# Loads of the first expert weights issued from ScalarE's queue, three tiles ahead

### What does this kernel compute?

```python
x = x + attention(layernorm(x))          # x is 4 x 1024 x 128, f32
n = layernorm(x)
expert_id = argmax(n @ wr + br)          # 8 experts, one for each token
h = gelu(n @ w1[e] + b1[e])              # 128 -> 512
y = h @ w2[e] + b2[e]                    # 512 -> 128
out = x + y                              # of each token's own expert
```

### Which lines change?

The load of `up` moves from SyncE's program to ScalarE's, where the one for tile t + 3 stands at the head of the step in which tile t's `x_t` is copied; the first three stand before all steps. SyncE keeps the load of rows. `steps`, which all engines use, now writes out the last turn too.

```diff
+    AHEAD = 3
...
-            with eng.Fori(2, TURNS) as turn:
+            with eng.Fori(2, TURNS - 1) as turn:
                 for s in range(BUFS):
                     step(turn, s)
+            for s in range(BUFS):
+                step(TURNS - 1, s)
             for s in range(DOWN):
                 step(TURNS, s)
...
                     sp.dma_start(row_in[p][:], sorted_rows[bass.ds(first, P), :]).then_inc(in_loaded[p], 16)
-                    e = expert_of(sp, t)
-                    if beyond(t, BUFS):
-
-                        sp.wait_ge(h_ready, t - BUFS + 1)
-                    sp.dma_start(up[p][:], w1[bass.ds(e, 1)].rearrange("o h f -> (o h) f")).then_inc(up_loaded[p], 16)
...
         @block.scalar
         def _(act):
+            def load_up(t, p):
+
+                e = expert_of(act, t)
+                if beyond(t, BUFS):
+
+                    act.wait_ge(h_ready, t - BUFS + 1)
+                act.dma_start(up[p][:], w1[bass.ds(e, 1)].rearrange("o h f -> (o h) f")).then_inc(up_loaded[p], 16)
+
             def step(turn, s):
+                t, p, use = tile(turn, s, -AHEAD)
+                if exists(turn, t):
+                    load_up(t, p)
                 t, p, use = tile(turn, s, 0)
...
+            for t in range(AHEAD):
+                load_up(t, t)
             steps(act, step)
```

### Where does the old version spend its time?

The page is one execution under the profiler, slowest core; times in us unless marked ns, Lnnn a source line. Parts: engine busy times, 40 slices in busy tenths (PEclk is TensorE's granted clock), DMA queues, the critical chain, the costliest instruction groups (busy, mean ns, idle before and its releaser), DMA issues. The chain is left out here.

```text
span 1014.1 us, 19752 instructions
## 1 busy us (share of the span) xinstructions
PE 889.8 (88%) x5265; PEld 304.7 (30%) x5266; DVE 773.2 (76%) x1134; ACT 635.8 (63%) x1212; POOL 153.3 (15%) x274
## 2 busy tenths in 40 slices
PE   4634799999999999999999999999998687629896
PEld 2310112222222222222222222222211576519875
DVE  6929779999999999999989999899960367635543
ACT  2230278888888888888888888888888211104332
POOL 4550000000000000000000000000000034314444
PEclk9775589999999999999999999999999666559999
DMA  4456131423414324143241332413331644136663
GB/s 114 177 156 192 49 106 31 120 75 86 123 51 112 85 74 129 50 106 90 69 137 49 100 96 64 137 51 98 105 91 73 204 128 138 46 108 198 185 181 99
DMA packets 61137, 108.61 MB, mean 107 GB/s; under 512 B 20026, under 2 KB 35773, under 8 KB 54992
## 3 DMA queue, kind: packets, MB, share of 16 engines
q1 hardware_dynamic: 57712, 101.37, 34.9%
q0 software_dynamic: 2816, 6.32, 1.7%
q10 hardware_dynamic: 576, 0.53, 0.2%
HBM read 82.86 MB, written 25.84 MB: 107 GB/s over the span
## 5 line engine op out<-in xcount | busy, mean ns | idle before, releaser
L540 DVE TENSOR_REDUCE neg_max<-m_ps 128x1 f32<-128x1024 f32 x512 | 601.5, 1218 | 66.0 <-PE m_ps L602 64.7
L576 ACT ACTIVATE probs<-s_ps 128x512 f32<-128x512 f32 x1024 | 554.0, 598 | 143.5 <-PE s_ps L621 138.6
L621 PE MATMUL s_ps<-exp_q,exp_k 75*128 75x512 bf16 x1024 | 313.8, 389 | 3.6 <-ACT probs L576 3.6
L632 PE MATMUL o_ps<-probs,v_sb 128*9 128x512 f32 x2048 | 271.0, 601 | 0.9 <-ACT probs L576 0.7
L602 PE MATMUL m_ps<-max_k,max_q 56*128 56x512 bf16 x1024 | 172.3, 401 | 30.6 <-DVE neg_max L540 16.4
L621 PEld LDWEIGHTS s_ps<-exp_q,exp_k 75*128 75x128 bf16 x1024 | 60.4, 97 | 295.2 <-ACT probs L576 289.7
L515 POOL TENSOR_TENSOR neg_pieces<-neg_t,zero_row 128x32 bf16<-128x32 f32 x32 | 8.0, 250 | 638.3 <-DVE neg_t L546 638.3
L602 PEld LDWEIGHTS m_ps<-max_k,max_q 56*128 56x128 bf16 x1024 | 48.6, 93 | 182.0 <-issue 115.3
L1167 DVE TENSOR_TENSOR pre<-h_ps,b_sb 128x512 f32<-128x512 f32 x40 | 27.6, 691 | 49.6 <-PE h_ps L1216 48.9
L632 PEld LDWEIGHTS o_ps<-probs,v_sb 128*9 128x9 f32 x2048 | 30.5, 88 | 107.6 <-ACT probs L576 88.8
L1216 PE MATMUL h_ps<-x_t,up 128*128 128x128 f32 x320 | 46.3, 290 | 7.8 <-DMA up<-w 7.0
(11 more groups left out here) (114 smaller groups left out, 442.8 us busy)
## 6 DMA issues: line engine op xcount, KB each, us to landing
max_q<-q_parts SPq DMA_DIRECT2D x68, 192.0 KB
max_k<-k_parts SPq DMA_DIRECT2D x68, 192.0 KB
up<-w SPq DMA_DIRECT2D x40, 256.0 KB, 2.8
exp_q<-q_parts SPq DMA_DIRECT2D x48, 192.0 KB
exp_k<-k_parts SPq DMA_DIRECT2D x48, 192.0 KB
ctx_raw<-ctx_sb SPq DMA_DIRECT2D x32, 256.0 KB, 2.0
raw<-ctx_raw SPq DMA_DIRECT2D x8, 1024.0 KB, 5.8
row_in<-sorted_rows SPq DMA_DIRECT2D x40, 128.5 KB, 2.5
```

The costliest lines, as they stand in the source:

```text
L540: nc.vector.tensor_reduce(neg_max[:, hf, col:col + 1], m_ps[u % 2][:], mybir.AxisListType.XY, ALU.max, negate=True).then_inc(m_free, 1)
L576: nc.scalar.activation(probs[t % 2][:, j, :], s_ps[s_bank(par, n)][:], ACT.Exp, scale=QK_SCALE).then_inc(exp_done, 1)
L621: nc.tensor.matmul(s_ps[s_bank(par, n)][:], exp_k[par][0:SCORE_ROWS, j, kc * P:(kc + 1) * P], exp_q[par][0:SCORE_ROWS, j, hf * HALF:(hf + ...
L632: last = nc.tensor.matmul(o_ps[j * QUAD:j * QUAD + VW, :], v_sb[par][:, kc, j, :], probs[t % 2][:, j, :], start=(kc == 0), stop=(kc == TIL ...
```

### What were the times without the change?

| what | value |
|---|---|
| median time | 1014.37 us |
| profiled execution, its time / its span | 1016.58 us / 1014.1 us |
| first h product of the expert stage starts | 908.93 us |
| last store by GpSimd starts | 1008.13 us |
| 904 to 926 us: PE / DVE / ACT busy, granted clock | 17.19 / 8.34 / 7.82 us of 22, 0.76 |
| 945 to 965 us: the same | 18.05 / 10.56 / 7.43 us of 20, 1.00 |
| 981 to 1014 us: the same | 23.55 / 13.32 / 8.69 us of 33, 0.94 |
| load of up, SyncE's issue to landing, median | 2.8 us |
| load of rows, the same | 2.5 us |

### Faster or slower?

The edit saved 1.1% of the run time.

The changed kernel took 1000.62 us (median of 6 runs, 998.75 to 1004.18) against 1013.1 us (6 runs): ratio 0.9888, 95% interval 0.9868 to 0.9909, or 12.5 us less. The profiled execution has a span of 996.9 us, 17.2 us less than before. The expert stage accounts for 11.2 of them: from GpSimd's first instruction of it to the start of its last store it took 1008.13 - 904.17 = 103.96 us before and 990.92 - 898.13 = 92.79 us after. The other 6 us came earlier, in code that is the same in both (the attention's last score products start at 787.2 and 781.6 us); single executions differ that much there. I therefore compare kernels by the stage.

What follows compares the result with a forecast made beforehand. SyncE's issuing was taken to bound the expert stage, with VectorE next; 1014.4 us less 7 us over some 32 tiles gave 1007.4, predicted as 1007.5 us, range 1001.5 to 1014.

Steps and rivals of the forecast that it cites:

- SyncE's issuing bounds some 32 of the 40 tiles: Expert stage: SyncE's loads of rows and up take 2.52 us a tile without waits and hold some 32 tiles.
- ScalarE has room: Expert stage: ScalarE, with 0.90 us of work a tile, can take the 1.2 us load, needing 2.2 us without overlap.
- feared lasting round of 2.55 us: Rival, expert stage: ScalarE's issue doesn't overlap, each copy comes late, total 1018 us; slower by over 0.5% had chance 0.12.
- VectorE's two reads of the expert number set the next bound: Expert stage after the change: VectorE's two reads keep its round at an estimated 2.1 to 2.25 us.
- 32 tiles x 0.22 us = 7 us: Expert stage: 2.2 to 2.25 us a tile in place of 2.45 over some 32 tiles, saving 7 us.
- the unrolled turn moves nothing that I can price: Expert stage's last turn: writing it out was given no size in the sum.
- the start comes about even: Start of expert stage: four loads precede ScalarE's first x_t copy but run side by side; even, at worst 1 us later.

### Why was the prediction half right?

**Main cause.** Before, each tile cost SyncE two rounds of read, register work and DMA issue, 2.2 us in the written-out turns and 2.4 us in the loop, with no wait in them, while the other engines could go at 1.9 to 2.2 us. Taking one of the two off SyncE is what made the expert stage faster, by 11.3 us from the first tile's `pre` to the last one's (93.16 to 81.87 us). In the kernel before, leaving out only SyncE's read of the expert number, with everything still on one queue, gave 1002.9 us against 1011.65; in the changed kernel, giving SyncE a second read and an issue of only 2 KB took the time from 1000.62 back to 1008.8 us. A better use of the DMA engines is not the cause: loads of up landed after 3.1 us, not sooner than the 2.8 us of before. Nor is TensorE's clock: both kernels made the first two tiles' products of h at a granted clock of 0.50, and from about 915 us before and 909 us after it was 1.00 up to the last tile.

The Trainium skill, "DMA: Bandwidth & Descriptors", section "Issuing engines are not separate DMA queues", says that starting DMAs on several engines saves only the sequencer's time to start them, which is usually small beside the DMA. The runs agree with the first half. The second half holds for the issue itself (0.33 us against 2.8 us from issue to landing), less so with its address work (1.1 to 1.2 us); but issues of one engine follow each other while landings overlap, so it was those 1.1 to 1.2 us, twice a tile, that set the pace.

**That SyncE's issuing bounds some 32 of the 40 tiles** was right: its issues of up spanned 94.19 us, the tiles' `pre` 93.16 us, and the chain of waits names TensorE until the eighth tile and SyncE from there. The sum took SyncE's tile at 2.45 us without saying from where, while its rows gave 2.52; the loop's mean was 39.22 / 16 = 2.45 us. TensorE's own tile is 1.90 us, not the 2.03 us that was read from a round in the loop.

**That ScalarE has room** was right, and its issue overlaps its work, which the sum had not asked for: 1.14 us pass from Gelu's start to the issue's end, and TensorE waited for x_t at the first two tiles only (1.8 us in all). The feared lasting round of 2.55 us in the loop of copy, h, pre and Gelu did not come.

**That VectorE's two reads of the expert number set the next bound** was right: with one of them left out the kernel took 996.33 us, and the loop's part of the stage, tiles 15 to 31, went from 35.24 to 31.89 us. The size, 2.2 to 2.25 us a tile, meets the loop's mean of 35.24 / 16 = 2.20 us, partly by luck: it was an estimate without a working, nine of the 16 loop rounds took 2.07 to 2.10 us, and the mean is higher by seven rounds of 2.17 to 2.61 us around the starts of the turns, which the prediction did not name. It was wrong to give that figure to the whole stage. In the written-out turns the rounds are 1.91 to 1.92 us, with VectorE in the chain of waits there too, and with one read less they fell to TensorE's own 1.89 to 1.90.

**The step that failed** is the size of the term "32 tiles x 0.22 us = 7 us", together with "the unrolled turn moves nothing that I can price". The count of tiles was right and the saving on each was not, since one new pace was taken for looped and written-out turns alike:

| tiles | before, us a tile | after | saved, us | by the term |
|---|---|---|---|---|
| 7 to 15, written out | 2.34 | 1.95 | 3.1 | 1.8 |
| 15 to 31, the loop | 2.45 | 2.20 | 4.0 | 3.5 |
| 31 to 39, written out after the change only | 2.44 | 1.96 | 3.9 | 1.8 |

With 0.3 us from the first seven rounds that is 11.3 us in place of 7. In the last turn a tile went from the slowest kind of round, SyncE's in the loop, to the fastest, written out on every engine; with that turn left in the loop on all engines but ScalarE its 8 tiles took 17.17 us and not 15.69, so the writing out is worth some 1.5 us. These sizes come from single traces, which differ by up to 1.2 us in a part where the code is the same; how the miss divides among the parts is known no better.

The time was missed by 6.9 us, 1000.6 in place of 1007.5. This term is 4.3 of them. Another 1.3 us is chance: the sum started from the 1014.37 us of three runs, and over six runs the kernel before took 1013.1 us. The last 1.2 us, 12.5 us timed against 11.3 us traced, is within what executions differ elsewhere in the kernel.

**That the start comes about even** was right: from GpSimd's first instruction of the stage to the first `pre` passed 911.13 - 904.17 = 6.96 us before and 905.21 - 898.13 = 7.08 us after, with four loads ahead of ScalarE's first copy.

### What carries over to other kernels?

Count the issues that one sequencer makes in a round, with the reads and register work ahead of each, and compare that sum with the round: an engine without any busy time and without any wait can be what sets the pace. When one bound is taken away, size the new round apart for each kind of code, written out or looped, since reads of run-time numbers and register work cost more in a loop: two loads took SyncE 2.18 us written out and 2.41 us in the loop, and VectorE's three operations with two reads 1.92 and 2.08 us. Then look for the same cost on the next engine: one read less on VectorE took another 4.6 us from the stage, where the change had taken 11.3.

### What did the runs show of the hardware?

- One load with an address that is worked out from a number read at run time cost SyncE 1.1 us in written-out code and 1.2 us in the loop: 0.27 us for the read, 0.15 us for register work, 0.33 us for the issue itself, and the rest in small register instructions and gaps. The size did not matter: 0.33 us for 2 KB and for 256 KB.
- The same register operation behind the read takes 190 ns on VectorE and 152 ns on SyncE, a ratio of 1.25 (medians), and the read 304 and 272 ns. The Trainium skill, "Advanced Engine Details and Errata", section "Clock Domains", gives the sequencers of VectorE and SyncE 0.96 and 1.2 GHz; the trace's ratio agrees with it.
- TensorE, with the clock granted in full, made a tile's 17 matrix products (8 of h, 8 of y and the transpose) in 1.89 to 1.90 us. At a granted clock of 0.50, at the start of the stage, the 8 of h took 2.08 us and not 1.06.
- ScalarE's sequencer read the expert number, did the register work and issued a DMA within 1.14 us of the start of a Gelu that itself took 0.63 us.
